# Expert rows added onto the residual rows by an accumulating scatter, one scatter at a time

### What does this kernel compute?

```python
# first layer, h = conditioned feed-forward of x
xf = layernorm(h) * gamma + beta                        # 2048 rows of 256
topk_p, topk_i = top_k(softmax(xf @ router_w.T), 2)     # two of 8 experts for each row
for eid in range(8):
    xe = xf * dense_gate[:, eid:eid+1]
    gate, up = split(xe @ gate_up_w[eid].T)
    out += (silu(gate) * up) @ down_w[eid].T
x = x + h + out                                          # the residual row plus two expert rows
# second layer starts with an adapter on the finished rows
a = relu(x @ W1[lang] + b1[lang]) @ W2[lang] + b2[lang]
n = layernorm(x + a) * gamma[lang] + beta[lang]
x = x + quantised_ffn(n)
```

### What does the change do?

The scatter adds its rows onto the residual rows in device memory (`compute_op=ALU.add`) instead of writing them to an array of their own. Since both ranks of a token add to the same row, each scatter waits for the one before it. Padding rows all go to 128 spare rows behind the residual rows. The residual rows are no longer loaded in the middle of the expert stage; after the last scatter the finished rows are loaded as `X`. The ring of expert rows and the additions on GpSimd and VectorE go.

```diff
-    res_dram = nc.dram_tensor("residual_rows", [TOK, D], F32).ap()
-    moe_dram = nc.dram_tensor("moe_rows", [TOPK * TOK + NBLK * P, D], F32).ap()
+    res_dram = nc.dram_tensor("residual_rows", [TOK + P, D], F32).ap()
...
-                nc.gpsimd.iota(pad_row, pattern=[[P, NBLK]], base=TOPK * TOK, channel_multiplier=1,
+                nc.gpsimd.iota(pad_row, pattern=[[0, NBLK]], base=TOK, channel_multiplier=1,
...
-                nc.gpsimd.iota(dest_f, pattern=[[TOK, TOPK], [P, NT]], base=0, channel_multiplier=1,
+                nc.gpsimd.iota(dest_f, pattern=[[0, TOPK], [P, NT]], base=0, channel_multiplier=1,
...
                 def scatter(i, u, links):
                     j = i * UNR + u
-                    if not (isinstance(i, int) and i == 0):
-                        pool.wait_ge(moe_stored[u], i * 16)
+                    if u:
+                        pool.wait_ge(moe_stored[u - 1], i * 16 + 16)
+                    elif not (isinstance(i, int) and i == 0):
+                        pool.wait_ge(moe_stored[UNR - 1], i * 16)
                     nc.gpsimd.tensor_copy(dest_col[:, u:u + 1], dest_i[:, bass.ds(j, 1)]).then_inc(mix_link, 1)
...
-                    nc.gpsimd.indirect_dma_start(moe_dram, bass.IndirectOffsetOnAxis(
-                        ap=dest_col[:, u:u + 1], axis=0), orow[u], None).then_inc(moe_stored[u], 16)
+                    nc.gpsimd.indirect_dma_start(res_dram, bass.IndirectOffsetOnAxis(
+                        ap=dest_col[:, u:u + 1], axis=0), orow[u], None, compute_op=ALU.add).then_inc(moe_stored[u], 16)
...
-                for b in range(NB):
-                    t = slice(b * TB, (b + 1) * TB)
-                    sp.dma_start(X[:, t, :], res_dram.rearrange("(n p) d -> p n d", p=P)[:, t]).then_inc(ffn1_in, 16)
                 sp.wait_ge(adapt_in, 6 * 16 * NB)
                 sp.wait_ge(ffn1_in, FFN1_LOADS)
                 for u in range(UNR):
                     sp.wait_ge(moe_stored[u], NI * 16)
-                for b in range(RB):
-                    load_rows(sp, b)
+                for b in range(NB):
+                    t = slice(b * TB, (b + 1) * TB)
+                    sp.dma_start(X[:, t, :], res_dram.rearrange("(n p) d -> p n d", p=P)[:, t]).then_inc(rows_in[b], 16)
...
-                def add_rows(b):
-                    q = b % RB
-                    pool.wait_ge(rows_in[q], 32 * (b // RB + 1))
-                    nc.gpsimd.tensor_tensor(rr[:, q, 0], rr[:, q, 0], rr[:, q, 1], ALU.add).then_inc(sum_done, 1)
...
-                        v.tensor_tensor(X[:, t, :], X[:, t, :], rr[:, b % RB, 0], ALU.add).then_inc(rows_used, 1)
...
-                        pe.wait_ge(rows_used, b + 1)
+                        pe.wait_ge(rows_in[b], 16)
```

More of the change, by code:

```diff
@@ L318, in store_xn @@
                     sp.wait_ge(res_done, g + 1)
-                    sp.dma_start(res_dram.rearrange("(b t p) d -> p b t d", t=TB, p=P)[:, bass.ds(g, 1)],
+                    sp.dma_start(res_dram[0:TOK, :].rearrange("(b t p) d -> p b t d", t=TB, p=P)[:, bass.ds(g, 1)],
                                  xb_sb[:, :, :]).then_inc(res_stored, 16)
@@ L892, in build @@
         base += NB
-        RB = 4
-        rr = adapt[:, base:base + RB * TOPK * TB * D].rearrange("p (q r t d) -> p q r t d", q=RB, r=TOPK, t=TB)
-        base += RB * TOPK * TB * D
         x2T = adapt[:, base:base + KD * S].rearrange("p (k s) -> p k s", k=KD)
@@ L905, in build @@
         adapt_in, ffn1_in = sem("adapt_in"), sem("ffn1_in")
-        FFN1_LOADS = 16 * (KD + 2 + 2 + NB)
-        rows_in = [sem(f"rows_in{q}") for q in range(RB)]
+        FFN1_LOADS = 16 * (KD + 2 + 2)
+        rows_in = [sem(f"rows_in{b}") for b in range(NB)]
         one_row = sem("one_row")
[L909 to L913, removed]
         wq_link, wt_ready, wt_done, wd_ready, wd_done, w_scaled = (sem(n) for n in (
@@ L1194, in build @@
         b2s = bet[:, :]
[L1196 to L1200, removed]
+        t2_done, t2c_done, m1_done, relu_done, m2_done, pre_done, pre_link = (sem(n) for n in (
+            "t2_done", "t2c_done", "m1_done", "relu_done", "m2_done", "pre_done", "pre_link"))
+        bn2_done, rstd2_done, nmr_done, nrm2_done, t3_done, t3c_done, max_done, cp_link = (sem(n) for n in (
+            "bn2_done", "rstd2_done", "nmr_done", "nrm2_done", "t3_done", "t3c_done", "max_done", "cp_link"))
+        nrm2_dve = sem("nrm2_dve")
         pT2, pA, pT3 = pR, pG[1], [pG[0], pL[0]]
         with nc.Block() as blk:
[L1205 to L1209, removed]
             @blk.gpsimd
@@ L1213, in _ @@
                 lk = linker(pool, cp_link)
-                def add_rows(b):
-                    q = b % RB
-                    pool.wait_ge(rows_in[q], 32 * (b // RB + 1))
-                    nc.gpsimd.tensor_tensor(rr[:, q, 0], rr[:, q, 0], rr[:, q, 1], ALU.add).then_inc(sum_done, 1)
-                for b in range(1, 3):
-                    add_rows(b)
                 for b in range(NB):
-                    if b + 3 < NB:
-                        add_rows(b + 3)
                     t = slice(b * TB, (b + 1) * TB)
@@ L1276, in _ @@
                         dve.wait_ge(m2_done, b + 1)
-                        dve.wait_ge(rows_used, b + 1)
+                        dve.wait_ge(rows_in[b], 16)
                         v.tensor_tensor(X3[:, t, :], pD[:, :, 0:D], X[:, t, :], ALU.add).then_inc(pre_done, 1)
```

### What does the profiler show before the change?

One profiled execution on the slowest core, in us unless ns is written; L12 is line 12 of the kernel. 1 busy time (PEld: TensorE's weight loads), 2 busy tenths in 40 slices (PEclk: granted clock), 3 DMA queues, 4 the chain that ended last, 5 costly groups with the idle time before them and its releaser, 6 DMA issues. The chain is left out here.

```text
span 651.3 us, 13090 instructions
## 1 busy us (share of the span) xinstructions
PE 584.2 (90%) x4269; PEld 424.5 (65%) x4270; DVE 439.3 (67%) x737; ACT 279.5 (43%) x401; POOL 178.3 (27%) x252
## 2 busy tenths in 40 slices
PE   5888989999999999998877998999999995987674
PEld 3777778878788888877445565666666663553253
DVE  2867796969688796968575453454444663795997
ACT  2665563535455454545010332333333332387622
POOL 1000120302112120302202344555555542640073
PEclk8999999999999999999699999999999999897988
DMA  8655254453625454451201238211111213500003
GB/s 271 235 190 202 74 180 130 162 177 104 208 62 201 133 193 125 148 177 48 64 1 29 62 87 282 92 57 56 56 56 56 64 42 105 178 1 1 0 1 129
DMA packets 51132, 72.31 MB, mean 111 GB/s; under 512 B 9061, under 2 KB 41189, under 8 KB 51110
## 3 DMA queue, kind: packets, MB, share of 16 engines
q1 hardware_dynamic: 47366, 61.79, 29.4%
q0 software_dynamic: 3744, 10.23, 4.9%
HBM read 60.60 MB, written 11.40 MB: 111 GB/s over the span
## 5 line engine op out<-in xcount | busy, mean ns | idle before, releaser
L586 PE MATMUL psum_half<-xt_area,ffn_area 128*128 (+1 forms) x512 | 140.3, 274 | 6.0 <-DVE ffn_area L445 4.3
L588 PE MATMUL psum_half<-xt_area,ffn_area 128*128 (+1 forms) x512 | 140.1, 274 | 0.0
L587 PE MATMUL psum_half<-xt_area,ffn_area 128*128 (+1 forms) x512 | 140.1, 274 | 0.0
L541 DVE SCALAR_TENSOR_TENSOR ffn_area<-stage,ffn_area 128x1024 f16<-128x1024 f32 x48 | 64.7, 1363 | 33.1 <-ACT ffn_area L424 33.1
L607 PE MATMUL psum_half<-ffn_area,hid_hl 128*128 128x256 f16 x256 | 69.9, 273 | 10.6 <-DVE E_out L451 7.3
L411 ACT ACTIVATE gelu_g<-psum_half 128x512 f32<-128x512 f32 x64 | 38.1, 595 | 82.3 <-PE psum_half L588 82.3
L610 PE MATMUL psum_half<-ffn_area,hid_hl 128*128 128x256 f16 x256 | 69.8, 273 | 0.0
L609 PE MATMUL psum_half<-ffn_area,hid_hl 128*128 128x256 f16 x256 | 69.8, 273 | 0.0
L1074 DVE SCALAR_TENSOR_TENSOR hid<-psum_half,xb_sb,gelu_g 128x512 f32<-128x512 f32 x39 | 29.3, 751 | 52.2 <-PE psum_half L1130 52.1
L424 ACT ACTIVATE ffn_area<-stage 128x1024 f16<-128x1024 f32 x48 | 49.5, 1050 | 32.0 <-DMA stage<-in_Wo 28.5
L1128 PE MATMUL psum_half<-moe_area,S_out 128*128 x156 | 59.2, 379 | 1.0 <-DVE S_out L1059 1.0
(11 more groups left out here) (211 smaller groups left out, 1127.8 us busy)
## 6 DMA issues: line engine op xcount, KB each, us to landing
stage<-in_Wi SPq DMA_DIRECT2D x16, 1024.0 KB, 4.9
stage<-in_guT SPq DMA_DIRECT2D x8, 1024.0 KB, 4.9
stage<-in_Wo SPq DMA_DIRECT2D x8, 1024.0 KB, 5.9
stage<-in_dnT SPq DMA_DIRECT2D x8, 512.0 KB, 3.5
ffn_area<-moe_rows SPq DMA_DIRECT2D x16, 256.0 KB, 3.7
moe_area<-in_xT SPq DMA_DIRECT2D x8, 256.0 KB, 4.8
moe_area<-in_sWi SPq DMA_DIRECT2D x4, 512.0 KB, 7.8
xb_sb<-in_x SPq DMA_DIRECT2D x8, 256.0 KB, 2.7
```

Of the source, the lines that this page charges most:

```text
L541: nc.vector.scalar_tensor_tensor(flat3(lo), src, scale, flat3(hi), ALU.mult, ALU.subtract).then_inc(conv_lo, 1)
L586: nc.tensor.matmul(o, wh[:, k, f], XTh[:, k, tok], start=(k == 0), stop=False)
L587: nc.tensor.matmul(o, wh[:, k, f], XTl[:, k, tok], start=False, stop=False)
L588: last = nc.tensor.matmul(o, wl[:, k, f], XTh[:, k, tok], start=False, stop=(k == KD - 1))
```

### What were the times without the change?

| what | before |
|---|---|
| device time, median of 3 | 655.92 us |
| span of the profiled execution | 651.3 us |
| busy share PE / DVE / ACT / POOL | 90% / 67% / 43% / 27% |
| hardware queue q1, share of 16 engines | 61.79 MB, 29.4% |
| software queue q0 (gathers and scatters) | 10.23 MB, 4.9% |
| device memory read / written | 60.60 MB / 11.40 MB |

### Faster or slower?

Run time went up by 3.2%.

The changed kernel takes 675.55 us (median of 4 runs, 671.13 to 677.43) against 654.83 us of the kernel before (median of 4 runs, 652.99 to 656.46): ratio 1.0316, with a 95% interval of 1.028 to 1.0352. It is slower by about 20.7 us. The profiled execution has a span of 669.4 us against 651.3.

What follows compares the result with a forecast made beforehand. The prediction took matmuls and the short VectorE and ScalarE steps between them to bound the expert stage; 655.9 + 7 (late landings) - 3.5 (residual loads moved) + 1.5 (last scatters) = 661 us, between 650 and 688.

Steps and rivals of the forecast that it cites:

- The direction and the mechanism: Expert stage: each scatter waits for the landing of the one before, which comes too late; slower by over 0.5%, chance 0.51.
- The landing: Expert stage: an accumulating scatter lands 3.7 us after issue, between 2.8 (tails overlap) and 4.2 us (tails add up).
- the term of the loop: Expert stage: each landing comes 0.2 us too late for its block, 36 times, +7 us.
- The steps of GpSimd behind the landing: Expert stage: at least about 1.0 us, the copy and a gap of 0.79 us, cannot be hidden before the next scatter.
- The period: Expert stage: scatters start 4.46 us apart, so a landing up to about 3.5 us after issue costs nothing.
- GpSimd has room left: Expert stage: matmuls and short VectorE and ScalarE steps bind, not GpSimd; a scatter's issue takes 1.0 us.
- The gain of 3.5 us: Middle of the expert stage: the 2 MB of residual loads leave, and with them a scatter's delay, about -3.5 us.
- The adapter stage gained little: Adapter stage: little gain, as eight loads still precede it and its first work stands behind 4.69 us of warming matmuls.
- The tail behind the last block: End of the expert stage: the last two scatters, now in series, add about 1.5 us.

### Why was the prediction too low?

The main cause, shown by the runs: an adding scatter lands 3.8 us after its issue instead of 2.4, GpSimd needs another 1.3 us from that landing to the next issue, and since each scatter waits for the one before, the expert blocks come 5.11 us apart instead of 4.57. From the first block's output to the last one's this costs 18.0 us in the profiled executions (195.0 against 177.0), where the whole kernel lost 20.7 us by its medians (675.55 against 654.83). Neither half alone costs as much: with the order but plain scatters the kernel took 652.91 us against 654.49 before on the same chip (the interval of the ratio holds 1), with the add but without the order 659.45. With GpSimd's loop over the blocks written out, the adding kernel took 652.26 us without the order and 660.16 with it, on one chip.

- The direction and the mechanism, a landing that comes too late for the next scatter, were right, and the time fell into the range of 650 to 688 us. The landing was put at 3.7 us, a choice between 2.8 (if the reading and the writing of the destination overlap) and 4.2 us (if they add up) that no row decided, and it was measured at 3.8. That is luck in part: the 3.7 us kept 1.00 us for the issue and so had 2.7 us behind it, and the runs show 1.60 and 2.2.
- The step that failed is the term of the loop: each landing was to come 0.2 us too late for a block, 36 times, which is +7 us. The steps of GpSimd behind the landing were put at about 1.0 us, by the copy and the gap of 0.79 us that lies between a copy and a gather. They are 1.3 us: 0.2 until the copy begins, 0.18 for the copy, 0.95 until the scatter. With 3.8 + 1.3 = 5.1 us against 4.57 the delay is 0.54 us a block, nearly three times the forecast, and the loop grew by 18.0 us, where the forecast had 7 less a gain of 3.5. The period was also read as 4.46 us, from one pair of scatters; every third distance is 4.75 and the mean is 4.57, which alone would have made the delay smaller.
- That GpSimd has room left was true of the kernel before and not of the one after. The prediction kept the issue of a scatter at 1.00 us; an adding one occupies GpSimd for 1.60 us, and GpSimd's own work of a block grows to 4.73 us, above the 4.57 us at which the blocks came before. With the add and without the order the kernel was 5 us slower (659.45 against 654.49). That it was GpSimd's time and not the transfers is shown by the same kernel with GpSimd's loop written out: its gap before a gather falls from 0.79 to 0.27 us, the blocks come 4.57 us apart again, and it takes 652.26 us against 654.44.
- The gain of 3.5 us that was forecast from taking the residual loads out of the middle of the stage did not come in the changed kernel. Before, two distances there were longer, 5.52 and 7.45 us, together 3.8 us above two ordinary ones; after, one of 8.53 us is 3.4 us above. The 2 MB of weights that are still loaded at the same place coincide with it: one scatter issued there landed after 7.2 us, and with the order the next one waits for all of it. Where the loop is otherwise as fast as before, some gain may show: 652.26 against 654.44 us (95% interval of the ratio 0.9938 to 0.9989), with the add, no order and GpSimd's loop written out, where the one longer distance there is 6.73 us, 2.2 above an ordinary one. That is about 2 us, and no run moved the residual loads alone.
- The adapter stage gained little, as forecast: from its first transposes to the end of the kernel it is 93.3 us in both. The tail behind the last block, where the last scatters are now in series, was put at 1.5 us more and is 2.7 us more (6.7 against 4.0 us from the last output to the first load).

How far the chain goes: with the wait for the landing behind the copy instead of ahead of it, and nothing else changed, the kernel took 664.96 us against 654.49; with all waits of GpSimd's loop against constants, in order and adding, 660.16 against 654.44. So a part of the 20.7 us is GpSimd's steps behind the landing, which can be shortened. The add cannot simply go without its order here, since both ranks of a token add to one row. The Trainium skill (DMA: Bandwidth & Descriptors, Rules for kernel authors) states that an accumulating transfer reads its destination and writes it later, so that another one's write in between is lost; no run here shows such a loss, as the runs without the order added to separate rows.

Not settled: how the 1.4 us of later landing divide. GpSimd's row is 0.60 us longer, which leaves 0.8 us behind it; no run here took the one without the other. Nor is it settled what of the written-out loop saves GpSimd's time: it drops waits on register values, and with them the register move and second wait that the kernel's helper puts ahead of some of them.

### What carries over to other kernels?

Where a transfer is put into a chain, with each waiting for the one before, compare the whole cycle from issue to the next issue with the period of the stage: the landing, and every step of the issuing engine behind it, in the state that the change makes (here 3.8 + 1.3 us against 4.57). An engine with room left can lose it when its instruction changes kind, so its own work of a period is to be added up again with the new duration. A gain from transfers taken out of a crowded stretch is safe only if what stays there does not delay the same thing.

### What did the runs show of the hardware?

An adding indirect scatter of 128 rows of 1 KB occupies GpSimd for 1.60 us and lands after 3.8 us, a plain one for 1.00 and after 2.4 us. The Trainium skill (Perfetto Trace Analysis, DMA Instruction — SWDGE (GPSIMD)) says that such a row ends when the descriptors are written and not when the data have moved; the trace agrees that the landing comes later, 1.4 us (plain) and 2.2 us (adding) behind the row's end. The software queue's part of the page, of the changed kernel, shows the same bytes as before (10.23 MB) in twice the packets (3,744 before, and also in the kernel with plain scatters in order):

```profile
q0 software_dynamic: 7488, 10.23, 9.6%
```

In GpSimd's loop with its counter in a register a gather starts 0.79 us behind its copy, with the loop written out and waits on constants 0.27 us; for an adding scatter it is 0.94 and 0.58 us.
